# Query pass of a fused two-block kernel: softplus of both halves side by side on ScalarE, and the turn back ahead of the numerators on TensorE

## The chip, the cores and the metric

The kernel runs on one core of a Trainium2 chip, in one launch. The metric is the device time of that launch in microseconds. Five engines work in order of their own instruction queues and meet at semaphores: TensorE (PE, with PEld for its weight loads), VectorE (DVE), ScalarE (ACT), GpSimd (POOL) and SyncE (SP), which issues nearly all DMAs.

## What is computed

Eight images of 256 channels, 128 x 128 pixels, fp32. Each image passes a group normalisation and an involution (layer 0), and then a group normalisation and a linear attention over 8 heads of 32 channels (layer 1). The change lies in layer 1, after the sums over all pixels (`kv` and the sum of k) are known:

```python
q = softplus(proj(Wq, bq)).reshape(b, p, c, n).transpose(0, 1, 3, 2)
k = softplus(proj(Wk, bk)).reshape(b, p, c, n)
v = proj(Wv, bv).reshape(b, p, c, n)
kv = einsum('bpmn,bpcn->bpmc', k, v)
norm = 1.0 / einsum('bpnc,bpc->bpn', q, sum(k, axis=-1) + EPS)
out = einsum('bpnm,bpmc,bpn->bpcn', q, kv, norm)
x = x + out
```

## The kernel before

An image lies whole in the on-chip memory as `X`, 128 partitions (channels) x 2 halves x 16384 pixels. It passes three stages: the involution, the pass over k (`k_of`, `kx_add`), and the query pass, which the change touches. The query pass goes over 32 blocks of 4 rows (512 pixels). All engines run loops of two blocks, so that each block has a parity `par` that picks its buffer. The first and last blocks are written out beside the loop. In the text, t is the number of a block.

The way of one block t through the engines:

- SyncE loads the stored normalised input of the block (two fp16 parts, `load_parts`), and later stores the result and loads a block of the next image in its place.
- TensorE, `q_of(t, par, h, half)` (L1145): the query projection of channel half h, six matmuls of 512 columns (L1154) into one PSUM bank per half. There is one bank for each half and not two, so the projection of t+1 waits until ScalarE has read the bank (`qz_read`).
- ScalarE, `q_log(t, par)` (L577), with z the projection: softplus(z) is relu(z) + ln(1 + exp(-|z|)). Abs reads the bank (L515) into `q_act`, Relu reads it (L586) into `q_sb` and tells `qz_read`, Exp (L519) and Ln (L521) work in place on `q_act`. An explicit `drain` stands ahead of Exp and of Ln, as each reads what the operation before wrote. `ql_ready` tells that Ln is done. Per half four operations and two drains, one half after the other.
- GpSimd, `q_sum` (L425): one add per half (L429), `q_sb` + `q_act`, then `q_ready`.
- TensorE, `numerators(t, par)` (L1182): 8 products of `q_sb` with `kv_w` (L1191; the trace shows 16 matmul records), into four PSUM banks. Waits for both sums of t (`q_ready`) and for the quotients of t-1, which free the four banks (`ratio_ready`). Tells `num_mm`.
- VectorE, `divide(t, par)` (L898): a reciprocal of the denominators (L889), a drain, two quotients (L893) into `ratio`, then `ratio_ready`. Then, in the same step, `add_output(t - 1)` (L907): when the turn of t-1 is done (`out_mm`), X += the turned result (L911), then `out_ready`. Then, in images 1 to 7, two statistics of the next image's input (L616).
- TensorE, `turn(t, par)` (L1195): eight transposes (L1202) of `ratio` back to channels-first, into two PSUM banks. Waits for `ratio_ready` of t and, as the two banks must be free, for `out_ready` of t-1, that is `add_output(t - 1)`.

`c_step(t, par, half)` (L1206) sets TensorE's order in each step: the projection of t+1, the numerators of t, the turn of t-1. VectorE's order in step t is: reciprocal, quotients of t, add of t-1, statistics. At the end of an image, block 31's division is placed behind six statistics and the group normalisation of the next image.

Of the kernel before, what the change touches and what calls it, by code (L numbers as in the profile page):

```python
# [23 lines left out]
ACT = mybir.ActivationFunctionType  # L24
# [3 lines left out]
HALVES = CH // P  # L28
# [8 lines left out]
NB = ROWS // BR  # L37
# [10 lines left out]
PAIRS = ROWS // 2  # L48
# [11 lines left out]
def two_block_kernel(nc, x, w1t, b1, wd, bd, w2t, b2, wk, bk, wq_in, wv_in, bq, bv, inside_in, turns_in, gmean_in, headmask_in, out,  # L60
# [4 lines left out]
    with ExitStack() as ctx:  # L65
        def sb(name, shape, dt=F32):
            return ctx.enter_context(nc.sbuf_tensor(name, shape, dt))

        def sem(name):
            return ctx.enter_context(nc.semaphore(name))  # L70
# [10 lines left out]
        w_scale = sb("w_scale", [P, 4])  # L81
# [9 lines left out]
        bq_s = sb("bq_s", [P, HALVES])  # L91
# [39 lines left out]
        def piece(n):  # L131
            at[0] += n
            return arena[:, at[0] - n:at[0]]
# [27 lines left out]
        q_act = piece(2 * HALVES * BP).rearrange("p (s h n) -> p s h n", s=2, h=HALVES)  # L161
        q_sb = piece(2 * HALVES * BP).rearrange("p (s h n) -> p s h n", s=2, h=HALVES)
# [12 lines left out]
        ps = ctx.enter_context(nc.psum_tensor("ps", [P, 8, 512], F32))  # L175
# [3 lines left out]
        QZ_BANK, NUM_BANK, OUT_BANK = 0, 2, 6  # L179
# [48 lines left out]
        kx_done = sem("kx_done")  # L228
# [3 lines left out]
        ql_ready = sem("ql_ready")  # L232
        qz_read = sem("qz_read")
        q_ready = sem("q_ready")
        num_mm = sem("num_mm")
# [35 lines left out]
        def first(s, n):  # L271

            return isinstance(s, int) and s < n
# [169 lines left out]
        def _(act):  # L443
            def gn_guess(n):

                act.wait_ge(gn_in, 3 * n + 3)
                nc.scalar.activation(gn_ln[:, :], gn_var[:, :], ACT.Ln)
                act.drain()
                nc.scalar.activation(gn_r0[:, :], gn_ln[:, :], ACT.Exp, scale=-0.5).then_inc(gn_root, 1)
# [48 lines left out]
            def sum_x1(i, b):  # L498

                act.wait_ge(x1_done, PAIRS * i + 2 * b + 2)  # L500
                for h in range(HALVES):
                    xa = X[:, h, bass.ds(b * BP, BP)]
                    if not (isinstance(b, int) and b == NB - 1):
                        nc.scalar.activation(unread[:, :], xa, ACT.Identity, bias=gn_neg[:, h:h + 1],
                                             accum_out=x1_sums[:, 0, h, bass.ds(b, 1)])
                        act.drain()
                    ins = nc.scalar.activation(unread[:, :], xa, ACT.Square, bias=gn_neg[:, h:h + 1],
                                               accum_out=x1_sums[:, 1, h, bass.ds(b, 1)])
                    if h == 0:
                        act.drain()  # L510
                ins.then_inc(x1_summed, 1)

            def softplus_log(dst, z, scale=1.0, bias=0.0, relu=None):

                nc.scalar.activation(dst, z, ACT.Abs, scale=scale, bias=bias)  # L515
                if relu is not None:
                    relu()
                act.drain()  # L518
                nc.scalar.activation(dst, dst, ACT.Exp, scale=-1.0)  # L519
                act.drain()  # L520
                return nc.scalar.activation(dst, dst, ACT.Ln, bias=1.0)  # L521
# [34 lines left out]
            def attention(i, last):  # L556
                sum_x1(i, NB - 1)
                gn_guess(2 * i + 1)

                def k_pair(u, par):  # L560
                    act.wait_ge(kz_mm, PAIRS * i + u + 1)
                    if not first(u, 2):
                        act.wait_ge(k_ready, PAIRS * i + u - 1)
                    softplus_log(k_act[:, par, :], ps[:, KZ_BANK + par, :], w_scale[:, 2:3]).then_inc(kl_ready, 1)
                    act.wait_ge(kt_mm, PAIRS * i + u + 1)
                    if not first(u, 2):
                        act.wait_ge(kx_done, PAIRS * i + u - 1)
                    nc.scalar.copy(xt_sb[:, par, :, 0:CH], ps[:, KT_BANK + par, :].rearrange("p (t m) -> p t m", t=2)
                                   ).then_inc(kt_evac, 1)

                k_pair(0, 0)
                k_pair(1, 1)
                with act.Fori(1, PAIRS // 2) as j:
                    k_pair(2 * j, 0)
                    k_pair(2 * j + 1, 1)

                def q_log(t, par):  # L577
                    if not first(t, 2):
                        act.wait_ge(q_ready, 2 * (NB * i + t) - 2)
                    for h in range(HALVES):  # L580
                        def relu():
                            if first(t, 1) and h == 0:
                                act.wait_ge(kx_done, PAIRS * (i + 1))
                            if not first(t, 2) and h == 0:
                                act.wait_ge(num_mm, NB * i + t - 1)
                            nc.scalar.activation(q_sb[:, par, h, :], ps[:, QZ_BANK + h, :], ACT.Relu,  # L586
                                                 bias=bq_s[:, h:h + 1], scale=w_scale[:, 3:4]).then_inc(qz_read, 1)

                        act.wait_ge(qz_mm, 2 * (NB * i + t) + h + 1)
                        softplus_log(q_act[:, par, h, :], ps[:, QZ_BANK + h, :], w_scale[:, 3:4], bq_s[:, h:h + 1],  # L590
                                     relu).then_inc(ql_ready, 1)

                q_log(0, 0)
                if not last:
                    act.wait_ge(fold_in, 3 * i + 3)
                    for par in range(2):
                        act.wait_ge(parts_stored[par], 16 * NB * (i + 1))
                    for k in range(TAIL):
                        t = NB - TAIL + k
                        act.dma_start(tail[:, k, :, :], x_v[i + 1, :, :, t * BP:(t + 1) * BP]).then_inc(tail_loaded, 16)  # L600
                q_log(1, 1)
                with act.Fori(1, NB // 2) as j:
                    q_log(2 * j, 0)
                    q_log(2 * j + 1, 1)
                if not last:
                    gn_guess(2 * i + 2)
# [348 lines left out]
        def _(pe):  # L955
# [144 lines left out]
            def attention(i, last):  # L1100
# [81 lines left out]
                def numerators(t, par):  # L1182

                    pe.wait_ge(q_ready, 2 * (NB * i + t) + 2)
                    if first(t, 1):
                        pe.wait_ge(fold_in, 3 * i + 3)
                    else:
                        pe.wait_ge(ratio_ready, NB * i + t)
                    for c in range(BR):
                        for h in range(HALVES):  # L1190
                            ins = mm(ps[:, NUM_BANK + c, h * NUM_COLS:(h + 1) * NUM_COLS],  # L1191
                                     q_sb[:, par, h, c * P:(c + 1) * P], kv_w[:, h, :], start=True, stop=True)
                    ins.then_inc(num_mm, 1)

                def turn(t, par):  # L1195

                    pe.wait_ge(ratio_ready, NB * i + t + 1)
                    if not first(t, 1):
                        pe.wait_ge(out_ready, NB * i + t)
                    for h in range(HALVES):  # L1200
                        for c in range(BR):
                            ins = mm(ps[:, OUT_BANK + h, c * P:(c + 1) * P], ratio[:, par, c, h, :], ident,  # L1202
                                     start=True, stop=True, is_transpose=True)
                    ins.then_inc(out_mm, 1)

                def c_step(t, par, half):  # L1206
                    if half is not None:
                        q_of(t + 1, 1 - par, 0, half)
                        q_of(t + 1, 1 - par, 1, half)
                    numerators(t, par)  # L1210
                    if not first(t, 1):
                        turn(t - 1, 1 - par)

                c_step(0, 0, 0)
                c_step(1, 1, 1)
                with pe.Fori(1, NB // 2 - 1) as j:
                    c_step(2 * j, 0, j)
                    c_step(2 * j + 1, 1, j + 1)
# [5 lines left out]
                if not last:  # L1224
                    keep_busy(NUM_BANK, 1)

            both_blocks(pe, involution, attention)


# [55 lines left out]
```

## Time and profile before

| | |
|---|---|
| median of 3 runs | 6721.88 us (6721.8 to 6722.04) |
| profiled execution | 6724.22 us, its span 6722.0 us |
| TensorE, matmul | 6348.6 us busy, 94% |
| VectorE | 5491.0 us, 82% |
| ScalarE | 4685.1 us, 70% |
| GpSimd | 3450.5 us, 51% |
| DMA | 555.5 MB, 83 GB/s on average |

An image takes some 830 us, of it the query pass some 185 us. The page gives averages over three stages with different limits, so its shares tell little of one stage; for that the trace is asked by stretch and in order of time. In the rows below, "start us, us" are the start of an instruction (or of a run of equal ones, merged) and its length; "[0.39 <-POOL arena L429]" is the idle time before it and what ended it. `arena` and `place` are large buffers in which `q_act`, `q_sb`, `ratio` and others are pieces, and `ps` is PSUM.

### The profile page before, as it was taken

The numbers are of one execution on the slowest core, as the hardware profiler recorded it, in microseconds if no ns is written. First come the engines' busy times: TensorE is split into PE (matmuls) and PEld (weight loads), VectorE is DVE, ScalarE is ACT, GpSimd is POOL, SyncE is SP. The second block draws the span as 40 slices with busy tenths as digits, with TensorE's granted clock in tenths as the row PEclk, the third lists the DMA queues.
The fourth block names the chain that finished last, engine by engine and source line by source line (L and its number), as shares of the span: only waits on it lengthen the run. The fifth ranks groups of instructions, "written<-read, shape, count | busy, mean of one in ns | idle before, by whom it ended". The sixth has DMA issues, their size and how long they took to land.

```text
span 6722.0 us, 153011 instructions
## 1 busy us (share of the span) xinstructions
PE 6348.6 (94%) x44820; PEld 5233.3 (78%) x44820; DVE 5491.0 (82%) x8156; ACT 4685.1 (70%) x8705; POOL 3450.5 (51%) x3076
## 2 busy tenths in 40 slices
PE   4999999999999999999999999999999999999999
PEld 3888678886788867888678786788867877688776
DVE  7988679886798868988689886898868987689874
ACT  3766877668676686766867668676696756967568
POOL 3970369603696036950379404794047930489204
PEclk9999999999999999999999999999999999999999
DMA  3002630026300272012720127101281012800125
GB/s 109 0 17 68 202 127 0 21 69 214 109 0 26 69 228 91 0 30 69 242 73 0 35 75 249 54 0 40 73 263 37 0 44 84 262 22 0 48 83 172
DMA packets 494756, 555.50 MB, mean 83 GB/s; under 512 B 25989, under 2 KB 291466, under 8 KB 494602
## 3 DMA queue, kind: packets, MB, share of 16 engines
q1 hardware_dynamic: 488890, 542.59, 25.4%
q10 hardware_dynamic: 5712, 11.01, 0.5%
q8 instruction: 77, 1.26, 0.1%
q14 instruction: 77, 0.63, 0.0%
HBM read 273.80 MB, written 268.70 MB: 81 GB/s over the span
## 4 chain that ended last, share of the span: by engine, by line
PE 58%; POOL 14%; issue 11%; ACT 6%; ACTq 5%; DVE 4%; POOLq 1%; DMA 1%; DVEq 1%; SPq 0%
PE ps L1132 13%; PE ps L1114 10%; POOL place L404 8%; PE ps L1041 8%; PE ps L1016 5%; ACTq L518 5%; PE ps L1191 4%; PE ps L1122 3%; POOL arena L397 3%; PE ps L1033 3%; ACT arena L519 3%; PE ps L1154 2%; PE ps L995 2%; PE ps L1111 2%; POOL arena L429 2%
## 5 line engine op out<-in xcount | busy, mean ns | idle before, releaser
L778 DVE TENSOR_TENSOR arena<-ps,arena 128x512 f32<-128x512 f32 (+2 forms) x2176 | 2368.4, 1152 | 1.4 <-issue 1.4
L429 POOL TENSOR_TENSOR arena<-arena 128x512 f32<-128x512 f32 x512 | 651.6, 1273 | 2902.5 <-ACT arena L521 2902.5
L404 POOL TENSOR_TENSOR place<-arena 128x768 f32<-128x768 f32 x1024 | 1869.9, 1826 | 32.1 <-DVE arena L778 29.4
L1132 PE MATMUL ps<-arena 128*128 128x257 f32 x4096 | 974.9, 380 | 13.1 <-DVE arena L851 13.1
L1041 PE MATMUL ps<-turns,place 128*128 128x128 f32 x6144 | 859.6, 276 | 75.7 <-POOL place L409 40.6
L515 ACT ACTIVATE arena<-ps,w_scale 128x512 f32<-128x512 f32 x512 | 351.8, 687 | 682.1 <-PE ps L1114 360.3
L1114 PE MATMUL ps<-wk_parts,arena 128*128 128x256 f16 x6144 | 818.2, 273 | 0.0
L1132 PEld LDWEIGHTS ps<-arena 128*128 128x128 f32 x4096 | 737.8, 190 | 102.0 <-DVE arena L851 18.9
L1041 PEld LDWEIGHTS ps<-turns,place 128*128 128x128 f32 x6144 | 692.9, 142 | 138.9 <-POOL place L404 90.6
L397 POOL TENSOR_TENSOR arena<-w_last,arena 128x256 f32<-128x256 f32 x1024 | 637.4, 622 | 262.3 <-DVE w_last L770 262.3
L1041 PE MATMUL ps<-turns,arena 128*128 128x128 f32 x5120 | 729.8, 274 | 2.7 <-DVE arena L778 2.7
L1016 PE MATMUL ps<-y,wdiag 128*128 128x256 f32 x3072 | 708.0, 379 | 3.6 <-ACT y L466 3.6
L519 ACT ACTIVATE arena<-arena 128x512 f32<-128x512 f32 x1024 | 645.0, 630 | 86.2 <-issue 15.4
L521 ACT ACTIVATE arena<-arena 128x512 f32<-128x512 f32 x1024 | 645.3, 630 | 69.6
L1114 PEld LDWEIGHTS ps<-wk_parts,arena 128*128 128x128 f16 x6144 | 601.1, 98 | 74.3
L1191 PEld LDWEIGHTS ps<-arena 128*128 128x128 f32 x4096 | 481.2, 190 | 194.0 <-POOL arena L429 192.8
L1041 PEld LDWEIGHTS ps<-turns,arena 128*128 128x128 f32 x5120 | 601.5, 143 | 30.8 <-issue 4.4
L1154 PE MATMUL ps<-arena,place 128*128 128x512 f16 x2560 | 617.9, 379 | 6.2 <-ACT arena L586 6.2
L1016 PEld LDWEIGHTS ps<-y,wdiag 128*128 128x128 f32 x3072 | 561.9, 190 | 76.9 <-ACT y L466 7.5
L1191 PE MATMUL ps<-arena 128*128 128x132 f32 x4096 | 529.7, 283 | 75.8 <-POOL arena L429 75.1
L849 DVE TENSOR_SCALAR arena<-ps,w_scale 128x512 f32<-128x512 f32 x512 | 384.4, 751 | 198.4 <-ACT arena L521 198.4
L496 ACT COPY arena<-ps 128x512 f32<-128x512 f32 x512 | 298.2, 584 | 318.7 <-PE ps L1004 308.3
(131 smaller groups left out, 10287.6 us busy)
## 6 DMA issues: line engine op xcount, KB each, us to landing
x_store<-arena SPq DMA_DIRECT2D x512, 256.0 KB, 2.3
out_dram<-X SPq DMA_DIRECT2D x256, 512.0 KB, 3.4
X<-x_in SPq DMA_DIRECT2D x235, 512.0 KB, 4.4
arena<-x_store SPq DMA_DIRECT2D x384, 256.0 KB, 4.0
place<-x_store SPq DMA_DIRECT2D x128, 256.0 KB, 4.6
arena<-x_in ACTq DMA_DIRECT2D x21, 512.0 KB, 4.8
X<-arena SPq DMA_DIRECT2D x21, 512.0 KB, 3.7
place<-wv_in SPq DMA_DIRECT2D x8, 256.0 KB, 2.7
```

The lines of the kernel that those rows point to most:

```text
L397: nc.gpsimd.tensor_tensor(prod[:, r, TAPS - 1, :].rearrange("p (g c) -> p g c", c=GC), w_last[:, r // 2, r % 2, :].unsqueeze(2).to_broadca ...
L404: ins = nc.gpsimd.tensor_tensor(sums[:, r % 2, :, :], prod[:, r, 0:KW, :], prod[:, r, KW:2 * KW, :], ALU.add)
L429: nc.gpsimd.tensor_tensor(q_sb[:, par, h, :], q_sb[:, par, h, :], q_act[:, par, h, :], ALU.add).then_inc(q_ready, 1)
L519: nc.scalar.activation(dst, dst, ACT.Exp, scale=-1.0)
L521: return nc.scalar.activation(dst, dst, ACT.Ln, bias=1.0)
L778: return nc.vector.tensor_tensor(prod[:, r, lo:lo + n, :].rearrange("p (r k) (g c) -> p r k g c", r=rows, c=GC), ps[:, W_BANK + r // 2, w: ...
L1016: ins = mm(ps[:, Y2_BANK, 0:2 * COLS].rearrange("p (r c) -> p r c", r=2), wdiag[:, e, kw, :], y[:, par, e:e + 2, kw:kw + COLS], start=(e = ...
L1041: return mm(ps[:, INV_BANK + r // 2, o:o + P], source, turns[:, k % KW, :], start=start, stop=stop, is_transpose=True)
L1114: ins = mm(z, x_parts[:, par, xp, h, t * P:(t + 1) * P], wk_parts[:, wp, h, :], start=False, stop=(h == 1 and xp == 1))
L1132: ins = mm(ps[:, KX_BANK + h, 0:XO], k_sb[:, par, t, h * P:(h + 1) * P], xt_sb[:, par, t, :], start=(first(u, 1) and t == 0), stop=(isinst ...
L1154: ins = mm(z, wq_parts[:, wp, ih, h * P:(h + 1) * P], q_parts[par][xp][:, ih, :], start=(xp == 0 and wp == 0 and ih == 0), stop=(xp == 1 a ...
L1191: ins = mm(ps[:, NUM_BANK + c, h * NUM_COLS:(h + 1) * NUM_COLS], q_sb[:, par, h, c * P:(c + 1) * P], kv_w[:, h, :], start=True, stop=True)
```

## The change

ScalarE's `q_log` no longer does one half after the other. For both halves it issues Abs and Relu, then one drain, then Exp for both, one drain, then Ln for both: eight operations as before, two drains for four. The waits stand where they stood relative to the operations that need them. `softplus_log` stays for the k pass, without its bias and relu. On TensorE, `c_step` calls `turn(t - 1)` ahead of `numerators(t)`.

```diff
--- before.py
+++ after.py
@@ -510,11 +510,9 @@
                         act.drain()
                 ins.then_inc(x1_summed, 1)
 
-            def softplus_log(dst, z, scale=1.0, bias=0.0, relu=None):
-
-                nc.scalar.activation(dst, z, ACT.Abs, scale=scale, bias=bias)
-                if relu is not None:
-                    relu()
+            def softplus_log(dst, z, scale=1.0):
+
+                nc.scalar.activation(dst, z, ACT.Abs, scale=scale)
                 act.drain()
                 nc.scalar.activation(dst, dst, ACT.Exp, scale=-1.0)
                 act.drain()
@@ -578,17 +576,21 @@
                     if not first(t, 2):
                         act.wait_ge(q_ready, 2 * (NB * i + t) - 2)
                     for h in range(HALVES):
-                        def relu():
-                            if first(t, 1) and h == 0:
-                                act.wait_ge(kx_done, PAIRS * (i + 1))
-                            if not first(t, 2) and h == 0:
-                                act.wait_ge(num_mm, NB * i + t - 1)
-                            nc.scalar.activation(q_sb[:, par, h, :], ps[:, QZ_BANK + h, :], ACT.Relu,
-                                                 bias=bq_s[:, h:h + 1], scale=w_scale[:, 3:4]).then_inc(qz_read, 1)
-
                         act.wait_ge(qz_mm, 2 * (NB * i + t) + h + 1)
-                        softplus_log(q_act[:, par, h, :], ps[:, QZ_BANK + h, :], w_scale[:, 3:4], bq_s[:, h:h + 1],
-                                     relu).then_inc(ql_ready, 1)
+                        z = ps[:, QZ_BANK + h, :]
+                        nc.scalar.activation(q_act[:, par, h, :], z, ACT.Abs, scale=w_scale[:, 3:4], bias=bq_s[:, h:h + 1])
+                        if first(t, 1) and h == 0:
+                            act.wait_ge(kx_done, PAIRS * (i + 1))
+                        if not first(t, 2) and h == 0:
+                            act.wait_ge(num_mm, NB * i + t - 1)
+                        nc.scalar.activation(q_sb[:, par, h, :], z, ACT.Relu, scale=w_scale[:, 3:4],
+                                             bias=bq_s[:, h:h + 1]).then_inc(qz_read, 1)
+                    act.drain()
+                    for h in range(HALVES):
+                        nc.scalar.activation(q_act[:, par, h, :], q_act[:, par, h, :], ACT.Exp, scale=-1.0)
+                    act.drain()
+                    for h in range(HALVES):
+                        nc.scalar.activation(q_act[:, par, h, :], q_act[:, par, h, :], ACT.Ln, bias=1.0).then_inc(ql_ready, 1)
 
                 q_log(0, 0)
                 if not last:
@@ -1207,9 +1209,9 @@
                     if half is not None:
                         q_of(t + 1, 1 - par, 0, half)
                         q_of(t + 1, 1 - par, 1, half)
-                    numerators(t, par)
                     if not first(t, 1):
                         turn(t - 1, 1 - par)
+                    numerators(t, par)
 
                 c_step(0, 0, 0)
                 c_step(1, 1, 1)
```

ScalarE, a block of the loop of the query pass, before. L515 is Abs, L586 Relu, L519 Exp, L521 Ln:

```order
L589 REGISTER_ALU [waits q_ready]
L515 ACTIVATE arena<-ps,bq_s,w_scale 128x512 [waits qz_mm]
L585 REGISTER_ALU
L586 ACTIVATE arena<-ps,bq_s,w_scale 128x512 [waits num_mm]
L519 ACTIVATE arena<-arena 128x512
L521 ACTIVATE arena<-arena 128x512
L589 REGISTER_ALU
L515 ACTIVATE arena<-ps,bq_s,w_scale 128x512 [waits qz_mm]
L586 ACTIVATE arena<-ps,bq_s,w_scale 128x512
L519 ACTIVATE arena<-arena 128x512
L521 ACTIVATE arena<-arena 128x512
```

The same block after (L581 Abs, L586 Relu, L590 Exp, L593 Ln):

```order
L579 REGISTER_ALU [waits q_ready]
L581 ACTIVATE arena<-ps,bq_s,w_scale 128x512 [waits qz_mm]
L585 REGISTER_ALU
L586 ACTIVATE arena<-ps,bq_s,w_scale 128x512 [waits num_mm]
L579 REGISTER_ALU
L581 ACTIVATE arena<-ps,bq_s,w_scale 128x512 [waits qz_mm]
L586 ACTIVATE arena<-ps,bq_s,w_scale 128x512
L590 ACTIVATE arena<-arena 128x512 x2
L593 ACTIVATE arena<-arena 128x512 x2
```

The second half's Abs and Relu have moved ahead of the first half's Exp and Ln.

TensorE, a block of the loop, before. L1154 is the projection, L1191 the numerators, L1202 the turn:

```order
L1154 MATMUL ps<-arena,place 128x512 [waits qz_read]
L1154 MATMUL ps<-arena,place 128x512 x5
L1154 MATMUL ps<-arena,place 128x512 [waits qz_read]
L1154 MATMUL ps<-arena,place 128x512 x5
L1184 REGISTER_ALU
L1191 MATMUL ps<-arena 128x132 [waits ratio_ready,q_ready]
L1191 MATMUL ps<-arena 128x132 x7
L1197 REGISTER_ALU
L1202 MATMUL ps<-turns,arena 128x128 [waits out_ready,ratio_ready]
L1202 MATMUL ps<-turns,arena 128x128 x7
```

After (L1156 projection, L1204 turn, L1193 numerators):

```order
L1156 MATMUL ps<-arena,place 128x512 [waits qz_read]
L1156 MATMUL ps<-arena,place 128x512 x5
L1156 MATMUL ps<-arena,place 128x512 [waits qz_read]
L1156 MATMUL ps<-arena,place 128x512 x5
L1199 REGISTER_ALU
L1204 MATMUL ps<-turns,arena 128x128 [waits out_ready,ratio_ready]
L1204 MATMUL ps<-turns,arena 128x128 x7
L1186 REGISTER_ALU
L1193 MATMUL ps<-arena 128x132 [waits ratio_ready,q_ready]
L1193 MATMUL ps<-arena 128x132 x7
```

The turn of the last block, with its waits for `out_ready` and `ratio_ready`, now stands ahead of the numerators. VectorE, GpSimd and SyncE keep their order.

## Rows read from the trace of the kernel before

**Rows 1.** Busy time by stretch: PE, PEld, DVE, ACT, POOL, clock, DMA share, GB/s.
```profile
743.99:903.80 159.81, 154.37 (x1010) 107.69 (x1009) 111.21 (x169) 147.04 (x225) 71.37 (x57) 1.00 0.83 269
```

**Rows 2.** Who waited for whom, 740 to 870 us: total, times, longest.
```profile
PE ps L1191 <- POOL arena L429: 4.5, 12, 0.4
ACT arena L515 <- PE ps L1154: 2.7, 11, 0.3
```

**Rows 3.** PE in order of time, steady query pass: start us, us.
```profile
787.55 2.07 PE L1191 MATMUL ps<-arena 128*128 128x132 f32 x16 [0.39 <-POOL arena L429]
789.46 1.04 PE L1202 MATMUL ps<-turns,arena 128*128 128x128 f32 x8
790.33 2.75 PE L1154 MATMUL ps<-arena,place 128*128 128x512 f16 x12
793.05 2.07 PE L1191 MATMUL ps<-arena 128*128 128x132 f32 x16
...
798.98 1.73 PE L1191 MATMUL ps<-arena 128*128 128x132 f32 x13 [0.40 <-POOL arena L429]
```

**Rows 4.** Reciprocals of blocks 2, 30 and 31 of image 0, in order of time.
```profile
743.99 0.36 DVE L889 RECIPROCAL rden<-ps 128x32 f32<-128x32 f32 x1 [1.73 <-PE ps L1191]
...
903.80 0.36 DVE L889 RECIPROCAL rden<-ps 128x32 f32<-128x32 f32 x1 [1.81 <-PE ps L1191]
...
912.18 0.29 DVE L889 RECIPROCAL rden<-ps 128x32 f32<-128x32 f32 x1
```

**Rows 5.** ACT in order of time, one half of a block and the next start.
```profile
794.66 0.76 ACT L515 ACTIVATE arena<-ps,bq_s,w_scale 128x512 f32<-128x512 f32 x1
795.33 0.77 ACT L586 ACTIVATE arena<-ps,bq_s,w_scale 128x512 f32<-128x512 f32 x1
796.17 0.63 ACT L519 ACTIVATE arena<-arena 128x512 f32<-128x512 f32 x1
796.87 0.63 ACT L521 ACTIVATE arena<-arena 128x512 f32<-128x512 f32 x1
797.41 0.76 ACT L515 ACTIVATE arena<-ps,bq_s,w_scale 128x512 f32<-128x512 f32 x1
```

**Rows 6.** DVE and POOL in order of time, same stretch.
```profile
789.66 0.36 DVE L889 RECIPROCAL rden<-ps 128x32 f32<-128x32 f32 x1 [1.80 <-PE ps L1191]
790.16 1.29 DVE L893 TENSOR_TENSOR arena<-ps,rden 128x512 f32<-128x512 f32 x2
...
791.37 1.22 DVE L911 TENSOR_TENSOR X<-ps,X 128x1024 f32 x1
...
796.87 1.22 DVE L911 TENSOR_TENSOR X<-ps,X 128x1024 f32 x1
...
797.65 1.27 POOL L429 TENSOR_TENSOR arena<-arena 128x512 f32<-128x512 f32 x1 [1.48 <-ACT arena L521]
```

**Rows 7.** End of image 0, in order of time: an add and the turn after it.
```profile
916.07 1.22 DVE L911 TENSOR_TENSOR X<-ps,X 128x1024 f32<-128x1024 f32 x1
...
917.43 1.94 PE L1202 MATMUL ps<-turns,arena 128*128 128x128 f32 x8 [3.35 <-DVE X L911]
```

**Rows 8.** End of the last image, in order of time, from block 30's numerators.
```profile
6702.43 2.07 PE L1191 MATMUL ps<-arena 128*128 128x132 f32 x16 [0.23 <-POOL arena L429]
...
6708.00 3.26 PE L1191 MATMUL ps<-arena 128*128 128x132 f32 x16 [2.63 <-POOL arena L429]
...
6714.21 1.29 DVE L893 TENSOR_TENSOR arena<-ps,rden 128x512 f32<-128x512 f32 x2
...
6715.55 1.97 PE L1202 MATMUL ps<-turns,arena 128*128 128x128 f32 x8 [2.94 <-DVE arena L893]
6717.56 1.23 DVE L911 TENSOR_TENSOR X<-ps,X 128x1024 f32<-128x1024 f32 x1 [2.06 <-PE ps L1202]
```

**Rows 9.** Start of the pass in image 0: numerators of blocks 1 and 2.
```profile
736.11 2.07 PE L1191 MATMUL ps<-arena 128*128 128x132 f32 x16 [1.34 <-POOL arena L429]
...
741.88 2.07 PE L1191 MATMUL ps<-arena 128*128 128x132 f32 x16 [0.25 <-POOL arena L429]
```

## Prediction, written before the changed kernel ran

> **What bounds the kernel now.** The change touches only the query pass, so I read that stage alone. First the busy times of one steady stretch of it, from the division of block 2 to that of block 30 of the first image [rows 1]: in 159.8 us TensorE works 154.4, ScalarE 147.0, VectorE 111.2 and GpSimd 71.4, at the full TensorE clock (1.00). Two engines are nearly full, so the order of waits decides. Second, who waited for whom in this pass [rows 2]: the numerators for GpSimd's sum, up to 0.4 us at a time, and ScalarE's first operation for a projection, up to 0.3. Third, TensorE's order in time [rows 3]. Numerators start at 787.55 (after 0.39 idle), the turn at 789.46, the query projection of the next block at 790.33, the next numerators at 793.05. So numerators, start to next start, take 1.91 us, a turn 0.87, a projection 2.72, and a block in which TensorE never waits takes 5.50. The next block took 5.93 (793.05 to 798.98), 0.40 of it idle. The two alternate. Over 28 blocks the reciprocals run from 743.99 to 903.80 [rows 4]: 159.81 / 28 = 5.71 us a block.
>
> The 0.40 idle comes from ScalarE: Abs 794.66, Relu 795.33, Exp 796.17, Ln 796.87, next Abs 797.41 [rows 5]. One half of a block costs it 2.75 us, two halves 5.50, and its waits for a projection [rows 2] bring it to 5.71. GpSimd adds after each Ln (the Ln of 796.87 ends at 797.50, the sum starts at 797.65 and takes 1.27, [rows 5, 6]), and the second sum frees the numerators.
>
> **ScalarE: two drains for four.** From the starts in [rows 5], all for 128x512: Abs to the next operation 0.67, an operation then a drain then Exp 0.84, Exp, drain, Ln 0.70, Ln to the next Abs 0.54. Side by side a block is Abs, Relu, Abs at 0.67 each, Relu with the drain 0.84, Exp 0.54, Exp with the drain 0.70, two Ln at 0.54: 5.17 us against 5.50, a saving of 0.33 a block. Two Exp in a row do not occur in the trace; between 0.54 (Ln to Abs, no drain) and 0.70 (with one) I take 0.54, and 0.70 would leave 5.33, still less than TensorE's 5.50. Two other things move. The second Relu ends 0.67 x 3 + 0.77 = 2.78 after the first Abs, where it was 2.75 + 0.67 + 0.77 = 4.2, so both banks of the projection come free sooner. Against it GpSimd's two sums no longer have ScalarE's work between them: they come back to back. The first Ln ends 3 x 0.67 + 0.84 + 0.54 + 0.70 + 0.63 = 4.72 after the first Abs, the sums are done at 4.72 + 0.15 + 2 x 1.27 = 7.4 (before: 2.75 + 2.21 + 0.63 + 0.15 + 1.27 = 7.0). This is latency, and hidden: the first Abs of block t+1 can start when the first half of its projection is done, about 1.9 + 2.7 / 2 + 0.1 = 3.4 us after the start of the numerators of t-1. So its sums are ready 10.8 us after these numerators, two blocks later: 5.4 a block. By this part alone TensorE would be the bound at 5.50.
>
> **TensorE: the turn ahead of the numerators.** No instruction is added; the turn of t-1 (eight transposes) goes from behind the numerators of t to before them. Two things hang on that. The turn waits for `ratio_ready` of t-1 and, because the two output banks must be empty, for `out_ready` of t-2, that is for `add_output(t - 2)`. VectorE reaches that add only in its step t-1: reciprocal of t-1, two quotients of t-1, then the add. And that step begins with the numerators of t-1. Before, the numerators of t stood first in the queue and needed only the ratio; the add was over by the time the turn came. Now the wait for the add stands ahead of the numerators, and with that a ring closes through both engines:
> - numerators start to reciprocal start: 787.55 to 789.66, 2.11 [rows 3, 6];
> - reciprocal start to the end of the add: 789.66 to 791.37 + 1.22 = 792.59, 2.93 [rows 6];
> - end of the add to the turn's start: not in the steady trace. At the end of an image an add starts at 916.07, ends at 917.29, and the turn starts at 917.43, 0.14; in the last image the quotients end at 6714.21 + 1.29 = 6715.50 and the turn starts at 6715.55, 0.05 [rows 7, 8]. I take 0.09;
> - turn to the numerators: the turn takes 0.87 to what follows it now [rows 3]; waited for it may take 0.11 more, as the first weights are then not loaded ahead. Bounds 0.87 and 0.98; I take 0.87, since numerators that do not wait should give such a tenth back.
>
> Sum 2.11 + 2.93 + 0.09 + 0.87 = **6.00 us a block**, bounds 5.93 to 6.10. The projection of the next block (2.7 us) lies inside the 5.13 - 1.91 = 3.2 us between numerators and turn, so it costs nothing, but it leaves 0.5 of the gap empty. Everything else has room: TensorE 5.50, ScalarE 5.17, sums 5.4, all under 6.00. The DMA share was 0.83 [rows 1] and falls with a longer block. What ScalarE gains is therefore not seen at all: its wait only moves to the projections.
>
> **The sum.** Steady: 28 x (6.00 - 5.71) = 8.2 us an image. At the start of the pass block 1 begins on ScalarE when it does now, and its sums come 0.4 later (7.4 for 7.0, above), so its numerators start at 736.5 where they started at 736.11; those of block 2 follow by one ring at 742.5 where they started at 741.88 [rows 9]: plus 0.6. The end of an image hangs on block 30's numerators and on VectorE's six statistics behind them: the reciprocal of block 31 comes 8.38 after that of block 30 [rows 4], and the new ring has the numerators of 31 start 6.0 after those of 30 and end 2.1 later. That is 8.1 after the start of those of 30, while the reciprocal now comes 2.11 + 8.38 = 10.5 after it: covered by 2.4. That makes 8.8 us for each of seven images, 61.6. The last image pays the same 8.8 up to block 30, but its end gets shorter: now the numerators of 30 start at 6702.43 and the last add at 6717.56, 15.1 apart [rows 8]. With the turn first it is 2.11 + 2.93 + 0.09 to the turn, 1.7 for it (twice 0.87) and 3.3 for the numerators, both at half clock as now after the idle time, 1.8 for reciprocal and quotients, 2.0 for the last turn: 13.9, so 1.2 less, 7.6. Together 69: from 6722.0 to 6791 as a span. The profiled execution took 6724.2 with what lies around its span and the median of the runs is 6721.9, so the median goes to **6791**.
>
> **Rivals.**
> 1. *The turn finds its banks empty*: the add it waits for is over before TensorE gets there. Then the ring is 2.11 + 1.79 + 0.05 + 0.87 = 4.8, TensorE's own 5.50 decides, and the change is worth 28 x 0.21 = 5.9 an image: 6722 - 47 = 6675. For it speaks that the turn never waits now. Against it speaks the code: the wait value names the add behind the newest quotients, and [rows 6] put its end 5.04 after the numerators' start, where TensorE is through with numerators and projection at 1.91 + 2.72 = 4.63. It would take a TensorE that lets the numerators pass a turn that waits. The trace says no: at 798.6 to 798.98 TensorE stood idle for GpSimd, though the turn behind had its ratio and its add (ended 796.87 + 1.22 = 798.09) [rows 3, 6]. Chance 0.05.
> The Trainium skill, page "TensorE: Matmul & The Clock Gate", section "Part 2: What happens when you issue a matmul", has it that only weight loads are pulled ahead and the matmuls themselves stay in program order; the idle 0.40 agrees.
> 2. *The ring closes, but is shorter than its terms* (steps overlap that I lay end to end), 5.65 to 5.77 a block: within 13 us of now. No row gives such a value; the bounds of the two unseen terms end at 5.93. Chance 0.04.
> 3. *The new gap costs the clock.* TensorE would stand idle 6.00 - 5.50 = 0.5 us in each block. After 2.6 us idle the numerators of [rows 8] took 3.26 where they take 2.07. If that held in the steady pass, numerators 3.1, projection and turn twice their time, 5.4 and 1.7, would make 10.2 a block, 28 x 4.5 = 126 us an image, above 7600. Against it: idle stretches of 0.4 in every second block leave the clock at 1.00 [rows 1], and TensorE would still work 5.5 of 6.0. Chance 0.03.
> The same page of the Trainium skill, section "Part 1: The HAM clock gate (the "warmup" mystery)", takes the low clock for the default that only activity lifts; by it the worst end would be this rival.
>
> **How the numbers follow.** The forecast (ring of 5.93 to 6.10) has 0.88. Its ends: 28 x (5.93 - 5.71) = 6.2 and 0.6 at the start, 6.8 an image, +53 with the last image's shorter end; 28 x (6.10 - 5.71) = 10.9, 11.5 an image, +91. From 6722 that is 6775 to 6813; with some 5 us for what I may have missed where a pass starts and ends, the range is 6770 to 6816; it leaves out rivals 1 to 3 and little else. About 0.2% (13 us) is what a measurement of this kernel can tell from no change: slower by more has 0.88 + 0.03 = 0.91, same 0.04, faster 0.05.
>
> **What would show it.** In the trace of the changed kernel: reciprocals spaced evenly at 6.0 us instead of 5.50 and 5.93 in turn; TensorE idle some 0.5 before each turn, released by VectorE's add, and none before the numerators; turn then numerators without a gap; ScalarE's eight operations in 5.2 us and then 0.8 of waiting; GpSimd's two sums back to back. The forecast is wrong if the idle time stands before the numerators, or if there is none.

## The result, and the profile after

The changed kernel takes 6784.98 us (median of 4 runs, 6783.7 to 6785.3) where the kernel before takes 6721.84: a ratio of 1.0094, 95% interval 1.0076 to 1.0111. It is slower by 63 us; forecast were 69. The profiled execution took 6783.7 us with a span of 6781.5, 59.5 more than the span before.

The page of the changed kernel: span, busy times, and the shares of the chain that ended last.

```profile
span 6781.5 us, 152520 instructions
...
PE 6338.1 (93%) x44820; PEld 5227.4 (77%) x44820; DVE 5489.1 (81%) x8156; ACT 4641.4 (68%) x8705; POOL 3439.3 (51%) x3076
...
PE 61%; issue 12%; POOL 11%; DVE 10%; DVEq 3%; ACT 1%; DMA 1%; POOLq 1%; ACTq 0%; SPq 0%
```

TensorE's busy time is nearly what it was (6338.1 for 6348.6) and its share falls. In the chain, VectorE now holds 10% and its queue 3%, where they held 4% and 1%, and ScalarE with its queue falls from 11% to 1%. So the path through the query pass no longer runs through ScalarE but through VectorE.

Who waited for whom in the query pass, 740 to 870 us, the view of [rows 2]:

```profile
POOL arena L429 <- ACT arena L593: 76.0, 22, 3.5
DVE rden L891 <- PE ps L1193: 40.9, 22, 1.9
...
ACT arena L581 <- PE ps L1156: 16.1, 22, 0.7
PE ps L1204 <- DVE X L913: 11.2, 22, 0.5
```

The numerators no longer wait for GpSimd in this stretch at all. In their place the turn waits for VectorE's add in each of 22 blocks, 0.5 us a time, and ScalarE waits 0.7 us a block for a projection. Before, these were 4.5 us of numerators waiting for GpSimd and 2.7 of ScalarE.

The steady pass of the changed kernel in order of time, engines together, the view of [rows 3, 6] (L1204 turn, L1193 numerators, L1156 projection, L891 reciprocal, L895 quotients, L913 add, L581 Abs):

```profile
787.49 1.06 PE L1204 MATMUL ps<-turns,arena 128*128 128x128 f32 x8 [0.52 <-DVE X L913]
...
788.39 1.97 PE L1193 MATMUL ps<-arena 128*128 128x132 f32 x16
...
790.19 2.75 PE L1156 MATMUL ps<-arena,place 128*128 128x512 f16 x12
790.39 0.36 DVE L891 RECIPROCAL rden<-ps 128x32 f32<-128x32 f32 x1 [1.86 <-PE ps L1193]
790.57 2.49 POOL L429 TENSOR_TENSOR arena<-arena 128x512 f32<-128x512 f32 x2 [3.48 <-ACT arena L593]
790.89 1.29 DVE L895 TENSOR_TENSOR arena<-ps,rden 128x512 f32<-128x512 f32 x2
791.69 0.78 ACT L581 ACTIVATE arena<-ps,bq_s,w_scale 128x512 f32<-128x512 f32 x1 [0.75 <-PE ps L1156]
792.10 1.21 DVE L913 TENSOR_TENSOR X<-ps,X 128x1024 f32 x1
...
793.46 1.06 PE L1204 MATMUL ps<-turns,arena 128*128 128x128 f32 x8 [0.52 <-DVE X L913]
...
794.36 1.97 PE L1193 MATMUL ps<-arena 128*128 128x132 f32 x16
...
796.54 2.50 POOL L429 TENSOR_TENSOR arena<-arena 128x512 f32<-128x512 f32 x2 [3.48 <-ACT arena L593]
```

Here the ring can be read term by term: numerators 788.39, reciprocal 790.39 (2.00), end of the add 792.10 + 1.21 = 793.31 (2.92), turn 793.46 (0.15), numerators 794.36 (0.90). The sum is 5.97. The idle 0.52 stands before the turn, put down to the add at L913; turn and numerators follow without a gap. ScalarE's next Abs at 791.69 waited 0.75 for its projection.

The reciprocals of blocks 2, 3, 30 and 31 of the first image, as in [rows 4]:

```profile
742.73 0.36 DVE L891 RECIPROCAL rden<-ps 128x32 f32<-128x32 f32 x1 [1.86 <-PE ps L1193]
...
748.63 0.36 DVE L891 RECIPROCAL rden<-ps 128x32 f32<-128x32 f32 x1 [1.86 <-PE ps L1193]
...
909.84 0.36 DVE L891 RECIPROCAL rden<-ps 128x32 f32<-128x32 f32 x1 [1.79 <-PE ps L1193]
...
918.23 0.29 DVE L891 RECIPROCAL rden<-ps 128x32 f32<-128x32 f32 x1
```

Blocks 2 to 30 take 909.84 - 742.73 = 167.11 us, 5.97 a block, where they took 159.81. The six statistics and the aggregation still set the reciprocal of block 31, 8.39 later, as before.

The starts of all 256 reciprocals, grouped by image, give where the 59.5 us of span come from:

| stretch, over the 8 images | before | after | difference |
|---|---|---|---|
| reciprocal of block 2 to that of block 30 | 159.8 to 160.0; last image 159.0 | 167.1; last image 165.4 | +56.9 |
| start of the launch to block 2 of image 0 | 744.0 | 742.7 | -1.3 |
| block 31 of one image to block 2 of the next | 660.8 to 661.4; last 657.0 | 660.9 to 663.2; last 659.4 | +6.4 |
| block 30 to block 31 | 8.4; last 9.25 | 8.4 to 8.6; last 7.3 | -1.6 |
| last reciprocal to the end | 8.2 | 7.4 | -0.9 |

### The profile page after: what moved, and what is told of

It is laid out like the page before. It is cut to its first block, busy times and chain, and to the rows that moved or that the text cites. A ratio compares the mean times of both kernels' runs of the same rounds, so it can differ in the third digit from the quotient of the medians.

```text
span 6781.5 us, 152520 instructions
## 1 busy us (share of the span) xinstructions
PE 6338.1 (93%) x44820; PEld 5227.4 (77%) x44820; DVE 5489.1 (81%) x8156; ACT 4641.4 (68%) x8705; POOL 3439.3 (51%) x3076
## 4 chain that ended last, share of the span: by engine, by line
PE 61%; issue 12%; POOL 11%; DVE 10%; DVEq 3%; ACT 1%; DMA 1%; POOLq 1%; ACTq 0%; SPq 0%
PE ps L1134 13%; PE ps L1116 10%; POOL place L404 8%; PE ps L1043 8%; PE ps L1193 7%; PE ps L1018 5%; DVE X L913 4%; PE ps L1204 4%; PE ps L1124 3%; POOL arena L397 3%; PE ps L1035 3%; PE ps L997 2%; PE ps L1113 2%; PE ps L1006 2%; DVE arena L780 2%
## 5 line engine op out<-in xcount | busy, mean ns | idle before, releaser
L429 POOL TENSOR_TENSOR arena<-arena 128x512 f32<-128x512 f32 x512 | 639.8, 1271 | 2969.3 <-ACT arena L593 2969.3
L1134 PE MATMUL ps<-arena 128*128 128x257 f32 x4096 | 975.0, 380 | 13.9 <-DVE arena L853 13.9
L515 ACT ACTIVATE arena<-ps,w_scale 128x512 f32<-128x512 f32 x512 | 351.9, 687 | 678.4 <-PE ps L1116 355.3
L1156 PE MATMUL ps<-arena,place 128*128 128x512 f16 x2560 | 620.6, 381 | 0.0
L581 ACT ACTIVATE arena<-ps,bq_s,w_scale 128x512 f32<-128x512 f32 x512 | 397.8, 777 | 202.4 <-PE ps L1156 187.9
L891 DVE RECIPROCAL rden<-ps 128x32 f32<-128x32 f32 x256 | 91.2, 356 | 546.2 <-PE ps L1193 546.0
L1193 PE MATMUL ps<-arena 128*128 128x132 f32 x4096 | 510.8, 279 | 11.9 <-POOL arena L429 11.9
L1193 PEld LDWEIGHTS ps<-arena 128*128 128x128 f32 x4096 | 487.5, 192 | 14.9 <-POOL arena L429 13.8
```

The costliest lines, as they stand in the source:

```text
L429: nc.gpsimd.tensor_tensor(q_sb[:, par, h, :], q_sb[:, par, h, :], q_act[:, par, h, :], ALU.add).then_inc(q_ready, 1)
L581: nc.scalar.activation(q_act[:, par, h, :], z, ACT.Abs, scale=w_scale[:, 3:4], bias=bq_s[:, h:h + 1])
L1134: ins = mm(ps[:, KX_BANK + h, 0:XO], k_sb[:, par, t, h * P:(h + 1) * P], xt_sb[:, par, t, :], start=(first(u, 1) and t == 0), stop=(isinst ...
L1156: ins = mm(z, wq_parts[:, wp, ih, h * P:(h + 1) * P], q_parts[par][xp][:, ih, :], start=(xp == 0 and wp == 0 and ih == 0), stop=(xp == 1 a ...
```

## The experiments

All were timed against the kernel before on the same chip; it took 6725.2 us in the first series and 6724.5 in the second, so differences are compared rather than times. "Per block" is the stretch from the reciprocal of block 2 to that of block 30 of an image, divided by 28.

| kernel | per block | against before | ratio (95%) |
|---|---|---|---|
| before | 5.71 | | |
| changed kernel | 5.97 | +63 | 1.0094 (1.0076 to 1.0111) |
| e1_act_only | 5.84 | +26 | 1.0039 (1.0025 to 1.0053) |
| e2_turn_only | 5.97 | +53 | 1.0080 (1.0063 to 1.0097) |
| e3_add_first | 5.41 | -85 | 0.9874 (0.9857 to 0.9890) |
| e4_longer_step | 6.38 | +158 | 1.0236 (1.0219 to 1.0253) |
| e5_longer_step_turn_last | 5.84 | +29 | 1.0043 (1.0026 to 1.0060) |
| e6_before_turn_and_add_first | 5.55 | -45 | 0.9933 (0.9917 to 0.9950) |
| e7_act_interleaved_turn_last | 5.62 | -21 | 0.9967 (0.9956 to 0.9979) |
| e8_act_interleaved_add_first | 5.36 | -87 | 0.9871 (0.9855 to 0.9888) |

### e1_act_only: ScalarE's half of the change alone

The changed kernel with the order of TensorE put back.

```diff
-                    if not first(t, 1):
-                        turn(t - 1, 1 - par)
                     numerators(t, par)
+                    if not first(t, 1):
+                        turn(t - 1, 1 - par)
```

> The changed kernel with the turn put back behind the numerators: ScalarE's half of the change alone. Theory A (the loss is the turn's wait for the add of the block before it, standing ahead of the numerators): the ring is open again, TensorE's own 5.50 us a block decides, evenly spaced; 28 x (5.71 - 5.50) = 5.9 us less an image than the kernel before, 0.5 us more at each start of a pass because GpSimd's two sums come back to back: some 6722 - 43 = 6679 us (6670 to 6690). Theory B (the loss comes from GpSimd's sums ending later, with ScalarE's half of the change): it stays near 6785. Theory C (ScalarE's order gains nothing by itself, TensorE being nearly full): 6722.

It took 6750.9 us: 26 more than before, not 43 less. All three expectations missed. ScalarE's half is a loss by itself. Blocks take 5.84 us, in turn 5.29 and 6.40. TensorE, ScalarE and GpSimd in e1, in order of time (L1193 numerators, L1204 turn, L1156 projection, L581 Abs, L429 the two sums):

```profile
793.62 2.07 PE L1193 MATMUL ps<-arena 128*128 128x132 f32 x16 [0.86 <-POOL arena L429]
...
795.53 1.04 PE L1204 MATMUL ps<-turns,arena 128*128 128x128 f32 x8
...
796.40 1.03 PE L1156 MATMUL ps<-arena,place 128*128 128x512 f16 x4
...
797.90 0.78 ACT L581 ACTIVATE arena<-ps,bq_s,w_scale 128x512 f32<-128x512 f32 x1 [1.16 <-PE ps L1156]
...
802.76 2.50 POOL L429 TENSOR_TENSOR arena<-arena 128x512 f32<-128x512 f32 x2 [3.90 <-ACT arena L593]
...
805.31 0.94 PE L1193 MATMUL ps<-arena 128*128 128x132 f32 x6 [0.87 <-POOL arena L429]
```

This is a ring that goes over two blocks and leaves VectorE out. Numerators of block t (793.62), turn (1.91 later), first half of the projection of t+2 (0.87), Abs of that half (1.50), both sums started (4.86) and done (2.50), numerators of t+2 (0.05): 11.69 us for two blocks. The projection of t+2 waits behind numerators and turn because TensorE takes them in that order; the numerators of t+2 wait for its sums. The kernel before is the same ring with ScalarE's older order in it. In it too the first Abs of every second block waited for the projection:

```profile
791.83 0.78 ACT L515 ACTIVATE arena<-ps,bq_s,w_scale 128x512 f32<-128x512 f32 x1 [0.25 <-PE ps L1154]
```

With [rows 3, 6]: numerators 787.55, turn 789.46 (1.91), projection 790.33 (0.87), Abs 791.83 (1.50), end of the sums 797.65 + 1.27 = 798.92 (7.09), numerators 798.98 (0.06), 11.43 for two blocks, which is the 5.71 measured. In e1 the way from the first Abs to the end of the sums is 4.86 + 2.50 = 7.36.

### e2_turn_only: TensorE's half alone

The kernel before with these lines moved, ScalarE untouched.

```diff
-                    numerators(t, par)
                     if not first(t, 1):
                         turn(t - 1, 1 - par)
+                    numerators(t, par)
```

> The kernel before with the turn ahead of the numerators, ScalarE's order as it was: TensorE's half alone. Theory A: the ring through turn, numerators, reciprocal, quotients and add takes the measured 5.97 us whatever ScalarE does, so about the changed kernel's time, less some 4 us for the sums that come earlier at the start: 6781 us (6775 to 6790), blocks spaced evenly at 5.97. Theory B: near 6722. If both halves cost something, it lies between.

6778.4 us, 53 more than before, blocks at 167.14 / 28 = 5.97 like those of the changed kernel to the hundredth, and the same wait of the turn, 740 to 870 us:

```profile
PE ps L1202 <- DVE X L911: 11.2, 22, 0.5
```

The ring through the add does not care what ScalarE does. The 10 us between e2 and the changed kernel (53 and 63; 8 between the profiled executions) are not in the steady pass. They lie between the passes and in the first blocks: in five images the changed kernel takes 0.35 us more for blocks 0 to 2, and three of its passes start late (last section).

### e3_add_first: the turn ahead, and its banks free in time

The changed kernel with VectorE's add moved the same way as TensorE's turn.

```diff
                     for t, par in ((2 * j, 0), (2 * j + 1, 1)):
-                        divide(t, par)
                         add_output(t - 1)
+                        divide(t, par)
```

The same is done in the first four blocks and for the add of block 29. The statistics stay behind both.

> The changed kernel, with VectorE's add of block t-1 moved ahead of the division of t (three places), so that the turn finds its banks empty. Theory A: the ring shrinks to 2.0 + 1.8 + 0.1 + 0.9 = 4.8 us, TensorE's 5.50 decides: 6670 to 6685 us, and no wait of the turn. Theory C (the turn ahead of the numerators costs by itself, as work put before them or through idle time of TensorE): stays near 6785.

6640.2 us, 85 less than before, and 30 below the expected range. With the wait gone, the kernel is 148 us faster than the changed one by their distances from before. No run moves the add alone, so how the gain divides between the add and the turn is not shown. Of the 84 us between the spans of e3 and of the kernel before, 66.5 are in the steady passes. Another 11.6 are in the stretch from block 30 to block 31, 7.3 us where it was 8.4 (5.5 for 9.25 in the last image): the add of block 29 now stands ahead of it. The remaining 6 are between the passes and at the end. TensorE in order of time (L1205 turn, L1194 numerators, L1157 projection):

```profile
789.38 2.07 PE L1194 MATMUL ps<-arena 128*128 128x132 f32 x16
791.28 1.03 PE L1157 MATMUL ps<-arena,place 128*128 128x512 f16 x4
...
793.87 1.04 PE L1205 MATMUL ps<-turns,arena 128*128 128x128 f32 x8
794.75 1.97 PE L1194 MATMUL ps<-arena 128*128 128x132 f32 x16
796.55 2.75 PE L1157 MATMUL ps<-arena,place 128*128 128x512 f16 x12
799.14 1.04 PE L1205 MATMUL ps<-turns,arena 128*128 128x128 f32 x8
800.20 2.07 PE L1194 MATMUL ps<-arena 128*128 128x132 f32 x16
```

From numerators to the next but one, 789.38 to 800.20, are 10.82 us: the two-block ring with the turn's 0.87 out of it, as the projection now follows the numerators directly (791.28). In a block without a wait TensorE needs 794.75 - 789.38 = 5.37.

### e4_longer_step: more work between quotients and add

```diff
+        spare = sb("spare", [P, 64])
...
                     quotient(t, par, 1).then_inc(ratio_ready, 1)
+                    nc.vector.reciprocal(spare[:, :], ident[:, 0:64])
```

> The changed kernel with one more VectorE operation (a reciprocal of 128x64 into an unused buffer, some 0.4 us) between the quotients and the add in each block. Theory A: it lies in the ring, so each steady block grows by all of it: 28 x 0.4 = 11 us an image, 8 images 90 us: 6875 us (6855 to 6895), spacing 6.4. Theory B or C: VectorE has 1.9 us of idle time in each block, the operation is hidden, and the time stays near 6785.

6882.9 us, 98 more than the changed kernel by their times, 95 by their distances from before. VectorE and TensorE in e4 (L896 quotients, L909 the added operation, L915 add, L1206 turn, L1195 numerators):

```profile
787.70 1.29 DVE L896 TENSOR_TENSOR arena<-ps,rden 128x512 f32<-128x512 f32 x2
...
788.91 0.54 DVE L909 RECIPROCAL spare<-turns 128x64 f32<-128x64 f32 x1
...
789.37 1.16 DVE L915 TENSOR_TENSOR X<-ps,X 128x1024 f32 x1
...
790.68 1.06 PE L1206 MATMUL ps<-turns,arena 128*128 128x128 f32 x8 [0.92 <-DVE X L915]
...
791.58 1.97 PE L1195 MATMUL ps<-arena 128*128 128x132 f32 x16
```

The step is 6.38 us and not 5.97, all of the 0.41 by which the add ends later (2.83 us after the start of the quotients and not 2.42), although VectorE is idle 1.86 us in each block. The turn's idle time grows from 0.52 to 0.92 with it. So reciprocal, quotients and add lie in the ring.

### e5_longer_step_turn_last: the same in e1

The line of e4, in the kernel of e1.

> e1_act_only (turn behind the numerators, ScalarE changed) with the extra VectorE operation of e4_longer_step, 0.41 us, between quotients and add. The first results gave e1 5.84 us a block and not 5.50. Theory D: what bounds it there is a ring over two blocks without VectorE: numerators, turn, half a projection of the block after next, ScalarE's eight operations, GpSimd's two sums: 1.90 + 0.87 + 1.46 + 0.05 + 4.87 + 2.50 = 11.65, 5.83 a block. VectorE is outside it, so the time stays at e1's 6751 (within 8). If VectorE's step were part of what bounds e1, it would grow by up to 28 x 8 x 0.41 = 91 us to 6842.

6753.2 us, 29 more than before where e1 is 26; the blocks stay at 163.6 / 28 = 5.84. Who waited for whom, 740 to 870 us:

```profile
DVE rden L892 <- PE ps L1195: 34.5, 23, 5.3
...
PE ps L1195 <- POOL arena L430: 9.7, 11, 0.9
```

With the turn behind the numerators the same operation costs nothing in the steady pass, and the numerators still wait for GpSimd. This holds up the ring that e1 showed: VectorE is not in it.

### e6_before_turn_and_add_first: what ScalarE's half is worth

The kernel before with the edits of e2 and e3 and ScalarE as it was.

> The kernel before, ScalarE as it was, with the turn ahead of the numerators and VectorE's add ahead of the division. Theory D: the kernel before is bound by the same two-block ring, 1.91 + 0.87 + 1.46 + 0.05 + 7.0 (ScalarE one half after the other, with the sums) + 0.05 = 11.4 for two blocks. With the turn out of it the ring is 10.5, 5.25 a block, and ScalarE's own 2 x 2.75 = 5.50 decides: 28 x (5.71 - 5.50) = 5.9 an image, 6722 - 47 = 6675 us (6665 to 6685). Theory E (the prediction's reading: ScalarE's throughput and stray waits make the 5.71): it stays near 6722.

6679.4 us, 45 less than before. Blocks take 155.5 / 28 = 5.55: the two-block ring would allow 5.25, ScalarE's own 5.50 decides. From 740 to 870 us ScalarE does not wait for a projection at all, and the numerators wait once:

```profile
PE ps L1192 <- POOL arena L429: 0.2, 1, 0.2
```

So before, the two-block ring made the 5.71, and not ScalarE's throughput. The time lies in the expected range by two errors that nearly cancel: the steady passes give 35 us and not 47, and the shorter stretch behind block 30, which was not reckoned with, gives 11.6 here as in e3. Once the ring is shorter, ScalarE decides, and only then do two drains for four pay: e3 is 40 us faster than e6 by their distances from before.

### e7 and e8: the first logarithm earlier

ScalarE's order in both, in place of the changed kernel's:

```diff
+                    absolute(0)
...
+                    positive(0)
+                    absolute(1)
+                    act.drain()
+                    exponential(0)
+                    positive(1)
+                    act.drain()
+                    logarithm(0)
+                    exponential(1)
+                    act.drain()
+                    logarithm(1)
```

> e1_act_only with another order on ScalarE: Abs 0, Relu 0, Abs 1, drain, Exp 0, Relu 1, drain, Ln 0, Exp 1, drain, Ln 1: three drains, the first Ln earlier. First Ln done 4.2 us after the first Abs in place of 4.7, second 5.4; GpSimd's sums end at 6.9 in place of 7.25. Theory D: the two-block ring goes from 11.69 to 11.35, 5.67 a block: 6751 - 28 x 8 x 0.17 = 6713 us (6700 to 6725). If the number of drains or ScalarE's busy time mattered, it would be no faster than e1's 6751.

6703.3 us, 21 less than before and 47 less than e1, with one drain more. Blocks went from 5.84 to 157.5 / 28 = 5.62, a little further down than the 5.67 worked out: from the first Abs (788.12) to the end of the sums (792.53 + 2.51 = 795.04) are 6.92 us for 7.36, which makes 11.24 for two blocks. What counts in this ring is how soon the first half reaches GpSimd.

> e3_add_first (turn and add first) with ScalarE's order of e7. Theory D: in e3 the ring without the turn, 10.82 for two blocks, is 5.41 a block as measured; with sums 0.35 earlier it is 5.24, and TensorE's own 5.37 decides: 6640 - 28 x 8 x 0.04 = 6631 us (6622 to 6640). If TensorE already decides in e3, no change from 6640.

6637.9 us, 87 less than before where e3 is 85: inside the expected span, but not to be told from e3 by its time. Its steady blocks take 150.2 / 28 = 5.36, as worked out (TensorE's own), which is 12 us over 8 images. In the profiled execution, itself 4 us above the median, all of that is gone outside the steady passes: block 2 came 3.3 us later than in e3 in image 0 and 0.6 to 3.5 later in each of the others, counted from block 31 of the image before. TensorE is busy 120.0 us of the 120 from 760 to 880. e3 and e8 both beat both kernels.

## Why the prediction was right, and where it was not

The time, 6785, lies 6 us from the forecast of 6791, and the mechanism is the one forecast: a ring through turn, numerators, reciprocal, quotients and add. e2 shows it without ScalarE's half, e4 by growing with a term of it, e3 by taking the wait out of it.

- **The ring's terms.** 2.11 + 2.93 + 0.09 + 0.87 = 6.00 was forecast, 2.00 + 2.92 + 0.15 + 0.90 = 5.97 measured. Numerators whose weight loads do not wait are 0.1 shorter, as the prediction supposed at the turn; the turn starts 0.15 after the end of the add, a hair outside the bounds of 0.05 and 0.14. Before, the weight loads of all 23 numerators from 740 to 870 us waited for GpSimd's sum; in the changed kernel none did. The 0.03, with slightly shorter steps of the first blocks, left the steady passes at 56.9 us where 65.6 were forecast, some 1 us less in each of seven images and 1.8 in the last. That is most of the 9.5 by which the spans missed (59.5 and 69); by the medians the miss is 6.
- **What is hidden.** ScalarE's gain is not seen in the steady pass: right, e2 and the changed kernel have the same 5.97. The projection inside the gap, leaving 0.5: 0.52.
- **Start of the pass.** 0.6 us an image, 4.8 in all, was forecast. In five images the blocks 0 to 2 took 13.3 for 12.85, so the mechanism gives 0.45; over all images the stretches up to block 2 gave 5.1. But image by image that is between -1.3 and +2.4. That the sum agrees is luck: its parts were in part other things (last section).
- **End of the last image.** 1.2 us less were forecast; the reciprocals say 1.95 + 0.87 = 2.8 less, against 0.4 more from block 30 to 31 in images 1 and 4 together. The rows, to be read against [rows 8]:

```profile
6764.83 1.97 PE L1193 MATMUL ps<-arena 128*128 128x132 f32 x16
...
6769.84 1.06 PE L1204 MATMUL ps<-turns,arena 128*128 128x128 f32 x8 [3.04 <-DVE X L913]
...
6770.74 3.36 PE L1193 MATMUL ps<-arena 128*128 128x132 f32 x16
6770.94 1.22 DVE L913 TENSOR_TENSOR X<-ps,X 128x1024 f32<-128x1024 f32 x1 [1.25 <-PE ps L1204]
6774.13 0.36 DVE L891 RECIPROCAL rden<-ps 128x32 f32<-128x32 f32 x1 [1.97 <-PE ps L1193]
...
6775.91 1.09 PE L1204 MATMUL ps<-turns,arena 128*128 128x128 f32 x8 [1.81 <-DVE arena L895]
6777.04 1.23 DVE L913 TENSOR_TENSOR X<-ps,X 128x1024 f32<-128x1024 f32 x1 [1.19 <-PE ps L1204]
```

Numerators of block 30 at 6764.83 to the last add at 6777.04 are 12.2, not 13.9: the two turns ran at the full clock (granted clock 1.00; 0.90 to the numerators and 1.13 to the add, where 1.7 and 2.0 were put in), and only the numerators of 31 were slow, 3.36 at a granted clock of 0.56, as forecast. The add of block 30 (6770.94) runs beside them.
- **ScalarE's block.** 5.17 forecast; the order takes 5.28 where nothing holds it (in e1, from one Relu at 786.90 to the next at 792.18). First Abs to the end of the sums: 7.4 forecast, 791.69 to 796.54 + 2.50 = 799.04, so 7.35.

**The step that failed** is the sentence that by ScalarE's half alone TensorE would be the bound at 5.50. e1 has 5.84 and is slower than before. The prediction had worked out the very ring, 3.4 + 7.4 = 10.8 for two blocks, but with the projection directly behind the numerators, which is the order of the changed kernel. In the order of before the turn stands between them: 10.8 + 0.87 = 11.7, 5.85 a block. The same slip gave the kernel before a wrong bound: 5.71 was read as ScalarE's 5.50 plus stray waits, but it is this ring with 7.09 for 7.36 (11.43 for two blocks, read under e1), and e6 shows that ScalarE's 5.50 only decides when the turn is out of it. In the changed kernel the add's ring is longer than both, so the slip cost nothing there; that it did not was luck and not reckoning.

**Rival 1** (banks found empty) did not happen, and its gain was priced too low as well: 5.50 a block was put in, e3 has 5.41, and TensorE's own time is 5.37, with a projection of 2.6 and not 2.72. By an estimate from e3's steady passes (6722 - 66.5) rival 1 would have been 6655 and not 6675; the rest of the way to 6640 is mostly e3's shorter stretch behind block 30, which rival 1 does not have. **Rival 3** did not happen either: the granted clock was 1.00 over the steady pass (742.73 to 909.84) with 0.52 idle in each block. **Rival 2** has nothing for it.

The Trainium skill, page "TensorE: Matmul & The Clock Gate", section "Part 2: What happens when you issue a matmul", says that matmuls stay in program order; the changed kernel agrees: in the rows above the sums ended at 790.57 + 2.49 = 793.06, and the numerators still stood behind the turn, which waited until 793.46.

## What to carry to other kernels

An operation moved ahead on an in-order engine brings its waits with it: look at what the newest value it waits for is queued behind on the other engine, and close the ring before counting a gain. Here the turn's move was a loss by itself (e2) and in the changed kernel; together with the same move on VectorE the kernel was 1.3% faster than before (e3). And where no engine is full, add up the ring over as many blocks as there are buffers, in the order in which each engine really takes its work: a saving in throughput that lengthens the way from the first input to the last output (e1) can be a loss.

## What was not expected of the hardware

In three of the eight images (1, 4 and 7) the changed kernel started its query pass late: from the first of the small products with `bv_row` (L1180) to the reciprocal of block 0 it took 7.74 to 7.76 us, in the other five 6.07. Granted clock (last column but two), first in image 1 and then in image 2, at the same place of the pass:

```profile
1557.00:1567.00 10.00, 8.90 (x41) 4.65 (x40) 2.58 (x9) 5.91 (x10) 2.49 (x2) 0.83 0.41 124
2395.00:2405.00 10.00, 8.90 (x55) 5.76 (x53) 2.56 (x9) 6.45 (x11) 2.50 (x2) 1.00 0.44 138
```

The stretch in image 1 had a clock of 0.83, so that part of it ran at 1.2 GHz and the rest at 2.4. Projections of block 1 there (four matmuls, then two):

```profile
1562.37 1.89 PE L1156 MATMUL ps<-arena,place 128*128 128x512 f16 x4
1564.06 1.06 PE L1156 MATMUL ps<-place 128*128 128x512 f16 x2
```

And in image 2:

```profile
2400.00 1.04 PE L1156 MATMUL ps<-arena,place 128*128 128x512 f16 x4
2400.87 0.59 PE L1156 MATMUL ps<-place 128*128 128x512 f16 x2
```

The four took 1.89 where they take 1.04, the two 1.06 for 0.59. In both images TensorE had come out of the same chain of small matmuls, with one idle gap of 1.10 us in it. In images 1 and 4 blocks 0 to 2 then took 12.3 us where they took 13.3, so of the 1.7 us some 0.7 were left at block 2; the rest of the +2.4 in image 4 has another cause, which stays open. The kernel before shows none of this in its profiled execution (the stretches from block 31 to block 2 of images 1 to 6 differ by 0.6 us). e8 has it in five images, e6 in three, e7 in one, and e1 to e5 in none. What decides whether the clock falls there was not tried. It may be one reason why the executions of one kernel differ by a few microseconds; that is not shown, as one execution of each has a trace. Gains of a few us, as from e3 (6639.4 to 6641.2) to e8 (6636.3 to 6642.2), cannot be told by the times.
